# TensorE's recurrence loop: eight steps a turn in three turns, in place of four steps a turn in seven

## The edit

TensorE's program now has steps 0 to 6 written out, steps 7 to 30 as three turns of eight steps, and step 31 written out. The sum of squares that the first turn held (after step 4) is written out with constant waits, and the new body holds two of them, after its second and its sixth step. The work and its order are the same, and no other engine's program is touched.

```diff
-LOOP_FROM, LOOP_STEPS = 3, 4
+LOOP_FROM, LOOP_STEPS = 7, 8
 LOOP_TURNS = (T - 1 - LOOP_FROM) // LOOP_STEPS
...
+            def sum_groups(squares_done, means_done):
+                pe.wait_ge(a_ss, squares_done)
+                pe.wait_ge(v_ms, means_done)
+                pe.matmul(psM[:, :], same_b[:, :], ssq[:, :], start=True, stop=True, skip_group_check=True).then_inc(p_ss, 1)
+
             for t in range(LOOP_FROM):
                 h_gates(t, t % 2)
...
                 x_gates(t + 1, (t + 1) % 2, t >= 1)
-            pe.wait_ge(c_same, 1 + J)
-            pe.wait_ge(v_gs, 2)
+                if t == G:
+                    pe.wait_ge(c_same, 1 + J)
+                    pe.wait_ge(v_gs, 2)
+                    sum_groups(G, 1)
             with pe.Fori(0, LOOP_TURNS) as turn:
                 for s in range(LOOP_STEPS):
                     t = turn * LOOP_STEPS + (LOOP_FROM + s)
...
                     h_gates(t, k)
                     x_gates(t + 1, 1 - k, True)
                     if s == 1:
-                        pe.wait_ge(a_ss, turn * G + G)
-                        pe.wait_ge(v_ms, turn + 1)
-                        pe.matmul(psM[:, :], same_b[:, :], ssq[:, :],
-                                  start=True, stop=True, skip_group_check=True).then_inc(p_ss, 1)
+                        sum_groups(turn * LOOP_STEPS + 2 * G, turn * 2 + 2)
+                    if s == 5:
+                        sum_groups(turn * LOOP_STEPS + 3 * G, turn * 2 + 3)
             h_gates(T - 1, (T - 1) % 2)
 
             keep_open(WARM_END, psY)
-            q = T // G - 1
-            pe.wait_ge(a_ss, T)
-            pe.wait_ge(v_ms, q + 1)
-            pe.matmul(psM[:, :], same_b[:, :], ssq[:, :],
-                      start=True, stop=True, skip_group_check=True).then_inc(p_ss, 1)
+            sum_groups(T, T // G)
```

## What the kernel has to compute

```python
def cell(h, x):
    gi = x @ W_ih + b_ih
    gh = h @ W_hh + b_hh
    i_r, i_z, i_n = jnp.split(gi, 3, axis=-1)
    h_r, h_z, h_n = jnp.split(gh, 3, axis=-1)
    r = jax.nn.sigmoid(i_r + h_r)
    z = jax.nn.sigmoid(i_z + h_z)
    n = jnp.tanh(i_n + r * h_n)
    h_new = (1.0 - z) * n + z * h
    return (h_new, h_new)
...
x = x + _L0_cond_ref(cond_2048, x, ...)      # the GRU, initial state cond
# then: rms norm of x, scaled and shifted by emb @ W_emb + b_emb, qkv, q/k rms norm,
# softmax attention per batch element, o + o @ W_out
x = x + _L1_cond_ref(x, cond_2048[:, None, :], ...)
```

## Baseline

| what | value |
|---|---|
| time, median of 3 runs | 165.32 us (164.39 to 166.14) |
| profiled execution | 164.44 us, its span 162.6 us |
| mean granted TensorE clock | 0.979 of full speed |
| TensorE matmul busy | 126.3 us (78%), 3928 matmuls |
| VectorE busy | 116.0 us (71%) |
| ScalarE busy | 72.0 us (44%) |
| recurrence, first `h_gates` to the last | 12.5 to about 98 us |
| chain that ended last | VectorE 48%, ScalarE 16%, issue 14%, TensorE 13% |

### One profiled run, no edit

The page is one execution under the profiler, slowest core; times in us unless marked ns, Lnnn a source line. Parts: engine busy times, 40 slices in busy tenths (PEclk is TensorE's granted clock), DMA queues, the critical chain, the costliest instruction groups (busy, mean ns, idle before and its releaser), DMA issues.

```text
span 162.6 us, 9185 instructions
## 1 busy us (share of the span) xinstructions
PE 126.3 (78%) x3928; PEld 97.9 (60%) x3928; DVE 116.0 (71%) x448; ACT 72.0 (44%) x263; POOL 49.7 (31%) x85
## 2 busy tenths in 40 slices
PE   5987655588878768687787878779999768997862
PEld 2446544487757556576665767568888546765631
DVE  2154629757888888888888887847743819999971
ACT  0302312124334232333433333029999999789420
POOL 6600009971280741302213024400043222443111
PEclk9999999779999999999999999999999987999999
DMA  1998970001000011000110001270000000011111
GB/s 30 263 235 178 216 159 6 4 6 43 21 2 0 2 32 33 0 2 0 30 37 0 0 0 31 60 238 0 2 0 0 4 0 4 15 53 36 46 55 65
DMA packets 13260, 7.76 MB, mean 48 GB/s; under 512 B 9912, under 2 KB 12216, under 8 KB 13240
## 3 DMA queue, kind: packets, MB, share of 16 engines
q1 hardware_dynamic: 12824, 6.69, 16.9%
q10 hardware_dynamic: 416, 0.81, 1.9%
HBM read 5.39 MB, written 2.10 MB: 46 GB/s over the span
## 4 chain that ended last, share of the span: by engine, by line
DVE 48%; ACT 16%; issue 14%; PE 13%; DMA 4%; ACTq 2%; DVEq 1%
DVE u_sb L564 6%; ACT vblk L410 6%; DVE H L567 5%; DVE bank L559 4%; DMA Whh<-in_L_cond_W_hh_dram 4%; ACT n_sb L387 4%; DVE rh L557 4%; DVE X L501 4%; DVE y L515 3%; PE bank L686 3%; DVE y L512 3%; PE psS L686 3%; DVE sm L626 3%; DVE mx L622 2%; DVE xT L492 2%
## 5 line engine op out<-in xcount | busy, mean ns | idle before, releaser
L379 ACT ACTIVATE r_sb<-bank 128x64 f32<-128x64 f32 x32 | 7.1, 223 | 48.6 <-PE bank L686 48.6
L686 PE MATMUL bank<-Whh,hT 128*32 128x64 f32 x512 | 14.1, 227 | 16.2 <-DVE hT L570 14.6
L686 PE MATMUL psS<-Wih,xT 128*32 128x64 f32 x1024 | 21.2, 222 | 4.0 <-issue 4.0
L686 PEld LDWEIGHTS bank<-Whh,hT 128*32 128x32 f32 x512 | 9.0, 111 | 20.2 <-DVE hT L570 19.1
L686 PE MATMUL psS<-Whh,hT 128*32 128x64 f32 x1024 | 20.9, 223 | 0.0
L686 PEld LDWEIGHTS psS<-Wih,xT 128*32 128x32 f32 x1024 | 17.4, 112 | 4.4 <-issue 4.4
L324 POOL TENSOR_TENSOR rms<-ms,half 128x4 f32<-128x4 f32 x8 | 8.2, 1027 | 37.7 <-DVE ms L505 37.7
L686 PEld LDWEIGHTS psS<-Whh,hT 128*32 128x32 f32 x1024 | 17.4, 113 | 0.0
L333 POOL TENSOR_TENSOR qkn<-qk,qkr 128x512 f32<-128x512 f32 x8 | 8.4, 1058 | 25.9 <-ACT qkr L403 20.9
L686 PE MATMUL bank<-Wih,xT 128*32 128x64 f32 x512 | 14.2, 228 | 1.0 <-issue 0.9
L564 DVE SCALAR_TENSOR_TENSOR u_sb<-z_sb,n_sb 128x64 f32<-128x64 f32 x32 | 10.9, 342 | 4.8 <-ACT n_sb L387 4.3
(11 more groups left out here) (113 smaller groups left out, 288.6 us busy)
## 6 DMA issues: line engine op xcount, KB each, us to landing
x_scratch<-X SPq DMA_DIRECT2D x16, 64.0 KB, 1.8
x1tok<-x_scratch SPq DMA_DIRECT2D x1, 1024.0 KB, 5.3
out_dram<-fin SPq DMA_DIRECT2D x8, 128.0 KB, 1.7
Wih<-in_L_cond_W_ih_dram SPq DMA_DIRECT2D x4, 192.0 KB, 3.9
Whh<-in_L_cond_W_hh_dram ACTq DMA_DIRECT2D x4, 192.0 KB, 5.7
Wqkv<-in_L_cond_W_qkv_dram SPq DMA_DIRECT2D x4, 192.0 KB, 4.6
X<-in_x_dram SPq DMA_DIRECT2D x4, 176.0 KB, 4.6
Wemb<-in_L_cond_W_emb_dram SPq DMA_DIRECT2D x4, 128.0 KB
```

What stands on the lines that cost most here:

```text
L686: last = pe.matmul(ps[32 * j:32 * j + 32, :, :], stationary, moving[:, :, C * j:C * j + C], start=start, stop=stop, skip_group_check=True)
```

## Timing with the edit

The edit cost 1.7% of the run time.

The changed kernel took 168.25 us (median of 4 runs) where the kernel before took 165.13 us: a ratio of 1.0173, 95% interval 1.0098 to 1.0248. One of the four, 169.84 us, fell in a slow state of the chip and is left out of the ratio. A second set of four gave 166.93 us against 164.81 us, 1.0140 (1.0055 to 1.0225). The change makes the kernel slower, by 2.9 and 2.3 us in the two sets, and by some 1 to 4 us by their intervals.

The account below looks back on a forecast made before the run. The prediction took a serial chain through TensorE's products, sigmoids, tanh, VectorE's updates and the transpose to set the time. It took 0.16 us for jumps from 165.32 us and added 0 for new code: 165.2 us, range 164.3 to 171.0.

Parts of the forecast that it names:

- Six packets more: TensorE's instruction queue: eight more steps become new code, which takes some six more packets of 16 KB.
- They cost nothing once the DMA engines are quiet: Extra code packets, wanted every 3.1 us after 36 us with DMA engines nearly idle, stop nothing: 0 added.
- The term of 0: The prediction's addition of 0 us for fetching the new steps' code in the longer body's first pass.
- The body of eight steps stays resident: TensorE's new loop body, about 1,600 instructions, up to eight packets, would just fit its instruction memory of 2,048.
- Four jumps less save 0.16 us: TensorE's loop: a jump back costs about 0.04 us; six jumps become two, so 4 x 0.04 = 0.16 us off.
- The step of 2.43 us: Recurrence: each step starts 2.43 us after the one before it, also inside a body.
- The way to slower that was named: Body's first packet gone at two jumps: 1.5 to 2.6 us stops, slower clock, some 170 us; slower by over 1%: 0.40.
- early stop: TensorE's first pass: three stops by no releaser, 0.85, 2.55 and 1.48 us, read as late code, expected to stay.

## Looking back

### Why the prediction was wrong

The main cause of the measured 2 to 3 us is the first pass through the longer body. TensorE's code comes in packets of 16 KB, one per 126 or 127 matmuls with their weight loads, and in this kernel a packet lasts about 3.1 us at the pace of most steps, while the next took 3.4 to 4.0 us to come. Before the change steps 7 to 30 (from the VectorE transpose that releases step 7 to the one that releases step 31) ran on code that was already there and took 61.1 us. After it steps 7 to 14 were new code: TensorE stopped five times, for 0.25 to 1.28 us, 3.4 to 4.0 us apart, and steps 7 to 30 took 63.05, 63.70 and 63.90 us in three profiles, 1.9 to 2.8 us more. With steps 0 to 6 written out and turns of four, which leaves four new steps, it was 0.9 us; with all steps written out, 24 new ones and no loop at all, it was 7.4 us. So it grows with the new steps and not with jumps or register waits.

Point by point:

- **"Six packets more": right.** The instruction queue moved 18 packets in place of 12.
- **"They cost nothing once the DMA engines are quiet": this is the step that failed.** The prediction put the need at one packet per 3.1 us, had seen fetches of 3.8 to 5.1 us only while the DMA engines were busy, and took the missing stops in steps 5 and 6 of the kernel before as proof that quiet DMA engines bring packets in time. They were no proof: by the starts of the transposes, steps 4 to 7 came 4.82, 2.61 and 2.94 us apart there. Two VectorE operations that take about 0.2 us in other steps took 1.71 and 1.83 us, each ending 0.1 us after a long operation of GpSimd, and then TensorE's granted clock was 0.68 from 31 to 36 us; so the two packets were wanted some 4.8 and 3.7 us after the one before (an estimate, counting 127 matmuls from the stop at 26.14 us). In another profile of that kernel, with four more filling matmuls behind the recurrence, the second of them was wanted sooner and did come 0.29 us late. In the first turn of the new body, at a granted clock of 1.0, the period showed itself as 3.4 to 4.0 us, with the DMA engines 0.01 to 0.19 busy. The term of 0 should have been 1.9 to 2.8 us. The five stops added up to 2.77, 3.61 and 3.54 us in the three profiles, of which 1.9, 2.6 and 2.8 us reached the end, because a stop also eats into the half microsecond that TensorE waits for the state in most steps anyway.
- **"The body of eight steps stays resident": right, and it was the right question for the worst case.** Neither jump back fetched anything: 18 packets are the 12 of before and the six for the new steps. A body of twelve steps did lose its head: it stopped for 3.88 us at its one jump and moved 11 packets more than its code needs once, 178.37 us in its single run. By the Trainium skill ("Runtime: NRT & Kernel Launch", Instruction fetch mechanics) TensorE holds 2,048 instructions, eight packets; the trace agrees, since a body of over six packets was kept and one of over nine was not.
- **"Four jumps less save 0.16 us": wrong in its reading, though small.** Step 19, which starts a turn, came 2.46 us after the step before it, where the two before that took 2.43 us. After the change the same step, now in the middle of a turn, takes the same 2.46 us. From step 16 to step 31 both kernels took 37.98 us, with three jumps before and with one after. A jump cost nothing that the trace shows, so nothing was to be saved. The step of 2.43 us that the prediction took for all holds for most of them: every fourth took 2.8 to 3.2 us, and the mean of the kernel before was 2.55 us.
- **The way to slower that was named was the wrong one.** The prediction put the possible loss at the jumps, as two stops with a slower clock behind them, some 170 us. It came as five short stops in the first turn. That the measured time lies inside the stated range, whose upper end was set by that other way, is luck.
- **The granted clock.** In one profile of the changed kernel the first projections ran at about half speed and added some 1.6 us; in another, after 2.04 us of idle time as against 2.06, they ran at full clock, and the span was still 2.5 us longer than before. A slow stretch there is therefore no steady part of the change's cost. It was also there with turns of four from step 7 and with all steps written out, and not in the one profile of the kernel before, so these few profiles don't tell whether the new code makes it more frequent. Over whole spans the mean granted clock, in the executions that the ratios rest on, was 0.974 in seven of the changed kernel and 0.976 in nineteen of the kernel before, which speaks against a large share; with turns of four from step 7 it was 0.962, with all steps written out 0.964. With fillers that close the idle gap in both kernels the changed one was still 0.9% slower, 1.5 us. Up to 1 us of share for the clock in the mean stays open.

The Trainium skill ("Runtime: NRT & Kernel Launch", Instruction fetch mechanics) calls the cost of crossing a 16 KB boundary "mostly hidden". For this TensorE program it is not: 0.25 to 1.28 us showed at each of the five crossings in the first turn of the changed kernel, in all three profiles.

### What to carry to other kernels

In this kernel TensorE's program paid for its code when it was first fetched, so what counted was not the number of turns or jumps but how much new code ran at full pace. Compare the time that the engine takes for one packet of code with the spacing of its stops with no releaser, and do so only in a stretch that nothing else slows: a packet that arrives in time during a slow stretch proves nothing. Bodies of four and eight steps stayed resident, and the longer one won nothing and added its own first pass; with twelve steps the second turn paid it again.

### What was not expected of the hardware

- A packet of 16 KB took 3.4 to 4.0 us to follow the one before it with the DMA engines 0.01 to 0.19 busy, hardly less than the 3.8 us between the second and the third early stop of the kernel before, where they were 0.38 busy.
- A jump back over some 800 or 1,600 instructions cost nothing that the timeline shows, while one over some 2,400 stopped TensorE for 3.88 us and left the rest of the turn without its code.
- The first projections fell to about half clock in one execution and not in another of the same kernel, after idle times of 2.06 and 2.04 us.
